# Expert weights of a two-mixture transformer layer: f16 halves stored to DRAM and loaded per tile, in place of a resident copy addressed by a register

## The edit

All halves lie in one SBUF array, 3072 bytes for each partition and expert. The f32 weights are loaded at the beginning, ahead of the first front's stores; the high halves are made in the first front after batches 4, 6 and 8 on ScalarE, the low halves after the same batches on VectorE. After the last front store of the first phase SyncE stores the array (3.1 MB) to DRAM. In each mixture SyncE loads the weights of one expert (393 KB) for each tile into one of five buffers, which take the place of the f32 staging array; the first five loads stand ahead of the first token load. TensorE reads these buffers at addresses fixed at build time and reads no table.

```diff
--- before.py
+++ after.py
@@ -31,6 +31,7 @@
 KR = 3 * GH * HD
 STORES = 16 * 3
 EARLY = (6, 9, 12)
+SPLITS = (4, 6, 8)
 LOADS = 16 * 6
 VC = 2 * HD + 1
 VS = HD + 1
@@ -45,6 +46,9 @@
 SLABS = CAP // TS
 SLAB = 16 * E
 XB = 6
+WB = 5
+W3 = 2 * 2 * HID
+WE = W3 + 2 * HC * P
 YB = 8
 YG = 4
 RW = P + 2
@@ -117,8 +121,7 @@
         ln = sb("ln", [P, 4])
         bo_b = sb("bo_b", [P, P])
         gw = sb("gw", [P, E])
-        w12 = sb("w12", [P, E, 2, 2, HID], F16)
-        w3s = sb("w3s", [P, 2, E, HC, P], F16)
+        w_all = sb("w_all", [P, E, WE], F16)
         ident = sb("ident", [P, P])
         ident16 = sb("ident16", [P, P], F16)
         identb = sb("identb", [P, P], BF16)
@@ -142,6 +145,12 @@
         v_hl = sb("v_hl", [P, RB, T, H, VC], F16)
         zeros = sb("zeros", [P, ZU * RW])
         stage12 = sb("stage12", [P, E, 2, HID])
+        w12 = w_all[:, :, 0:W3].rearrange("p e (w s h) -> p e w s h", w=2, s=2)
+        w3s = w_all[:, :, W3:WE].rearrange("p e (s c d) -> p s e c d", s=2, c=HC)
+        wbuf = stage12[:, :, :, :].rearrange("p a b c -> p (a b c)").bitcast(F16)[:, 0:WB * WE]\
+            .rearrange("p (n c) -> p n c", n=WB)
+        w12b = wbuf[:, :, 0:W3].rearrange("p n (w s h) -> p n w s h", w=2, s=2)
+        w3b = wbuf[:, :, W3:WE].rearrange("p n (s c d) -> p n s c d", s=2, c=HC)
         stage3 = sb("stage3", [P, E, HC, P])
         x_nats = sb("x_nats", [P, XB, 2, RW])
         y_out = sb("y_out", [P, YB, 2, P])
@@ -205,6 +214,7 @@
         upto_n = kst_f[:, 320:384].rearrange("p (a b) -> p a b", a=E)
         of_tile = kst_f[:, 0:NTI * E].rearrange("p (t e) -> p t e", t=NTI)
 
+        w_d = nc.dram_tensor("w_d", [E, P, WE], F16).ap()
         qk_d = nc.dram_tensor("qk_d", [B, P, 6, T * P], F16).ap()
         xs = nc.dram_tensor("xs", [ROWS, RW], F32).ap()
         ys = nc.dram_tensor("ys", [2 * CAP + NTI * TS, P], F32).ap()
@@ -234,9 +244,13 @@
         phases = [dict(shared, n=n, soft=soft, w=0 if soft else 1, back_links=4 if soft else 4,
                        **sems(n, of_soft if soft else of_linear)) for n, soft in enumerate((True, False, True))]
         e_in, last_ctx = sem("e_in"), sem("last_ctx")
+        x_loaded = [sem(f"x_loaded_{i}") for i in range(XB)]
+        w_loaded = [sem(f"w_loaded_{i}") for i in range(WB)]
         mixtures = [dict(**sems(f"m{n}", "x_turn x_hi_in h2f_in x_lo_in up_done silu_in hid_in hid_hi_in hid_lo_in down_done "
                                 "y_in dest_in tabled added add_chain chain"), n=n, e_in=e_in,
-                         x_loaded=[sem(f"x_loaded_m{n}_{i}") for i in range(XB)],
+                         x_loaded=x_loaded, w_loaded=w_loaded,
+                         x_base=[n * len(range(i, NTI, XB)) for i in range(XB)],
+                         w_base=[n * len(range(i, NTI, WB)) for i in range(WB)],
                          y_kept=[sem(f"y_kept_m{n}_{i}") for i in range(YG)],
                          y_got=[sem(f"y_got_m{n}_{i}") for i in range(RING)]) for n in range(2)]
         stored = [sem(f"stored_{n}") for n in range(RB)]
@@ -583,7 +597,7 @@
                 parts = ((0, 0), (0, 1), (1, 0))
 
                 def turn(t):
-                    pe.wait_ge(m["x_loaded"][t % XB], 16 * (t // XB + 1))
+                    pe.wait_ge(m["x_loaded"][t % XB], 16 * (m["x_base"][t % XB] + t // XB + 1))
                     if t >= 2:
                         pe.wait_ge(m["h2f_in"], t - 1)
                     for h in range(2):
@@ -591,7 +605,8 @@
                                                   ident[:, :])
                     ins.then_inc(m["x_turn"], 1)
 
-                def up(t, e):
+                def up(t):
+                    pe.wait_ge(m["w_loaded"][t % WB], 16 * (m["w_base"][t % WB] + t // WB + 1))
                     pe.wait_ge(m["x_lo_in"], t + 1)
                     pe.wait_ge(m["x_hi_in"], t + 1)
                     if t >= 2:
@@ -600,14 +615,13 @@
                         for hc in range(HC):
                             for i, (pw, px) in enumerate(parts):
                                 ins = nc.tensor.matmul(psum[2 * (t % 2) + w][:, hc * TS:(hc + 1) * TS],
-                                                       w12[:, bass.ds(e, 1), w, pw, hc * P:(hc + 1) * P]
-                                                       .rearrange("p a b -> p (a b)"),
+                                                       w12b[:, t % WB, w, pw, hc * P:(hc + 1) * P],
                                                        (x_hi, x_lo)[px][:, t % 2, :],
                                                        start=(hc == 0 and i == 0), stop=(i == 2),
                                                        skip_group_check=True)
                     ins.then_inc(m["up_done"], 1)
 
-                def down(t, e):
+                def down(t):
                     pe.wait_ge(m["hid_hi_in"], t + 1)
                     pe.wait_ge(m["hid_lo_in"], t + 1)
                     if t >= 2:
@@ -618,30 +632,25 @@
                                 o = hc * TS + h * P
                                 ins = nc.tensor.matmul(y_banks[t % 2][:, h * P:(h + 1) * P],
                                                        (hid_hi, hid_lo)[phid][:, t % 2, o:o + P],
-                                                       w3s[:, pw, bass.ds(e, 1), hc, :].rearrange("p a b -> p (a b)"),
+                                                       w3b[:, t % WB, pw, hc, :],
                                                        start=(h == 0 and hc == 0 and i == 0),
                                                        stop=(hc == HC - 1 and i == 2), skip_group_check=True)
                     ins.then_inc(m["down_done"], 1)
 
-                pe.wait_ge(m["tabled"], 1)
                 turn(0)
-                e_of = [None] * NTI
                 for t in range(NTI):
-                    e_of[t] = pe.value_load(tab_e[0:1, t:t + 1], min_val=0, max_val=E - 1)
                     if t + 1 < NTI:
                         turn(t + 1)
-                    up(t, e_of[t])
+                    up(t)
                     if t >= 2:
-                        down(t - 2, e_of[t - 2])
-                        e_of[t - 2] = None
+                        down(t - 2)
                 for t in (NTI - 2, NTI - 1):
-                    down(t, e_of[t])
+                    down(t)
 
             pe.wait_ge(consts, 1)
             for n, ph in enumerate(phases):
                 attention(ph)
                 if ph["soft"]:
-                    pe.wait_ge(w_split, 6)
                     experts(mixtures[n // 2])
 
 
@@ -712,6 +721,8 @@
             def front(ph):
                 for b in range(B):
                     front_step(ph, b)
+                    if ph is phases[0] and b in SPLITS:
+                        split_high(SPLITS.index(b))
                 if not ph["soft"]:
                     carry_out(ph, B - 2)
                     keys_out(ph, B - 1, 1)
@@ -840,8 +851,6 @@
                 front(ph)
                 for b in range(4):
                     iteration(ph, b, place=b, turn=b % 3)
-                    if ph is phases[0] and b:
-                        split_high(b - 1)
                 if ph["soft"]:
                     with sc.Fori(4, B) as b:
                         iteration(ph, b)
@@ -1015,6 +1024,8 @@
                     if ph is phases[0] and b == 4:
                         ve.wait_ge(ph["rstd"], 3)
                     front_step(ph, b)
+                    if ph is phases[0] and b in SPLITS:
+                        split_low(SPLITS.index(b))
 
             def add(m, b, c):
 
@@ -1174,10 +1185,11 @@
 
                 if n < 2:
                     es = slice(4 * n, 4 * n + 4)
-                    ve.wait_ge(w_split, 3)
+                    ve.wait_ge(w_split, 2 * n + 1)
                     nc.vector.tensor_tensor(w12[:, es, :, 1, :], stage12[:, es, :, :], w12[:, es, :, 0, :], ALU.subtract)\
                         .then_inc(w_split, 1)
                 else:
+                    ve.wait_ge(w_split, 2 * n + 1)
                     nc.vector.tensor_tensor(w3s[:, 1, :, :, :], stage3[:, :, :, :], w3s[:, 0, :, :, :], ALU.subtract)\
                         .then_inc(w_split, 1)
 
@@ -1253,16 +1265,12 @@
                     place_of(ph, B - 3)
                     x_step(ph, B - 2)
                 back_context(ph, B - 1)
-                if ph is phases[0]:
-                    split_low(0)
                 back_add(ph, B - 1)
                 if ph["soft"]:
                     choose(ph, B - 2)
                     place_of(ph, B - 2)
                     slots(ph, B - 2)
                     x_step(ph, B - 1)
-                    if ph is phases[0]:
-                        split_low(1)
                     choose(ph, B - 1)
                     place_of(ph, B - 1)
                     slots(ph, B - 1)
@@ -1352,8 +1360,6 @@
                     c.link(nc.vector.tensor_tensor(prob[:, :, 2], prob[:, :, 0], prob[:, :, 1], ALU.mult))
 
```

(20 more changed lines are left out.)

## The program it belongs to

```python
def moe_ff(x, gate_w, w1, w2, w3):                    # in both _L0_ffn_ref calls
    xf = x.reshape(b * t, d)
    scores = xf @ gate_w
    topk_scores, topk_idx = jax.lax.top_k(scores, TOPK)          # 2 of 8 experts
    topk_probs = jax.nn.softmax(topk_scores, axis=-1)
    weight = jnp.sum(jax.nn.one_hot(topk_idx, EXPERTS) * topk_probs[..., None], axis=1)
    h = jax.nn.silu(jnp.einsum('td,edh->eth', xf, w1)) * jnp.einsum('td,edh->eth', xf, w2)
    out_e = jnp.einsum('eth,ehd->etd', h, w3)
    return jnp.einsum('etd,te->td', out_e, weight).reshape(b, t, d)

def _L0_ffn_ref(x, ...):
    h = layernorm(x, ln1_scale, ln1_shift)
    x = x + attention(h, wq, wk, wv, wo, bo)          # causal softmax, 16 heads of 8
    h = layernorm(x, ln2_scale, ln2_shift)
    x = x + moe_ff(h, gate_w, w1, w2, w3)
    return x

x = L0_attn_x                                          # 16 x 256 x 128, f32
x = x + 0.5 * _L0_ffn_ref(_layernorm(x), ...)
x = x + _L0_attn_ref(_layernorm(x), ...)               # causal linear attention
x = x + 0.5 * _L0_ffn_ref(_layernorm(x), ...)          # the same weights as in the first
```

## Where the time went without the edit

| what | value |
|---|---|
| time, median of 3 runs | 1309.8 us (1308.25 to 1311.05) |
| span of the profiled execution | 1311.5 us |
| mean granted TensorE clock | 0.904 |
| TensorE matmul busy | 999.4 us, 76% |
| VectorE busy | 1079.9 us, 82% |
| ScalarE busy | 771.3 us, 59% |
| GpSimd busy | 541.8 us, 41% |
| DMA | 111.56 MB, 85 GB/s on average, 242 GB/s in the busiest of 40 slices |

### One profiled run, no edit

The page is one execution under the profiler, slowest core; times in us unless marked ns, Lnnn a source line. Parts: engine busy times, 40 slices in busy tenths (PEclk is TensorE's granted clock), DMA queues, the critical chain, the costliest instruction groups (busy, mean ns, idle before and its releaser), DMA issues.

```text
span 1311.5 us, 33571 instructions
## 1 busy us (share of the span) xinstructions
PE 999.4 (76%) x11497; PEld 747.4 (57%) x11644; DVE 1079.9 (82%) x2403; ACT 771.3 (59%) x1170; POOL 541.8 (41%) x767
## 2 busy tenths in 40 slices
PE   2789888888746998366788868898888888469980
PEld 2667666666634666245455546676666666346660
DVE  5789999999977887687588878799999999668876
ACT  1369877777734555133465544588777777445550
POOL 3402455546573666210023330014655555636660
PEclk8899999999958999577798878899999999689995
DMA  3573333233302332233221205211110110022326
GB/s 102 173 242 119 97 115 110 71 104 123 97 27 74 89 90 66 84 121 115 71 71 54 61 18 175 70 34 47 48 45 31 49 46 16 30 72 88 91 66 200
DMA packets 146338, 111.56 MB, mean 85 GB/s; under 512 B 15664, under 2 KB 140848, under 8 KB 146224
## 3 DMA queue, kind: packets, MB, share of 16 engines
q1 hardware_dynamic: 124080, 78.70, 20.6%
q0 software_dynamic: 9088, 18.76, 4.0%
q10 hardware_dynamic: 13056, 12.59, 2.8%
HBM read 43.49 MB, written 59.82 MB: 79 GB/s over the span
## 4 chain that ended last, share of the span: by engine, by line
DVE 39%; issue 21%; PE 15%; ACT 10%; POOL 8%; DMA 3%; DVEq 1%; ACTq 1%; SPq 1%; POOLq 0%
DVE negm L1067 8%; POOL ys L1492 4%; DVE negm L1071 3%; DVE p_lo L1330 3%; PE banks L445 3%; ACT pf L884 2%; DVE pf L1337 2%; DVE x_all L1025 2%; DVE p_lo L1079 2%; ACT p_hi L746 2%; PE banks L480 2%; ACT yb L773 1%; DVE p_lo L1083 1%; DVE st L1138 1%; DMA pf<-ys 1%
## 5 line engine op out<-in xcount | busy, mean ns | idle before, releaser
L729 ACT ACTIVATE pf<-banks 128x1536 f32<-128x1536 f32 x128 | 185.8, 1451 | 109.8 <-PE banks L467 108.3
L1079 DVE TENSOR_TENSOR p_lo<-pf,p_hi 128x1536 f16<-128x1536 f32 x128 | 223.8, 1748 | 1.4 <-ACT p_hi L746 1.2
L1492 POOL DMA_INDIRECT ys<-y_out,dest x156 | 149.8, 960 | 117.0 <-ACT y_out L890 92.0
L746 ACT CAST p_hi<-pf 128x1536 f16<-128x1536 f32 x128 | 188.6, 1474 | 2.0
L1443 POOL DMA_INDIRECT xs<-n_all,slot x128 | 164.8, 1288 | 55.0 <-issue 37.8
L1469 POOL TENSOR_SCALAR rs<-mv 128x2 f32<-128x2 f32 x32 | 46.2, 1445 | 325.2 <-DVE mv L1141 269.3
L1067 DVE TENSOR_REDUCE negm<-banks 128x4 f16<-128x1024 f32 x128 | 155.9, 1218 | 17.8 <-PE banks L445 8.7
L467 PEld LDWEIGHTS banks<-ident,negm 128*128 128x128 f16 x1536 | 119.5, 98 | 79.4 <-issue 4.1
L445 PE MATMUL banks<-kst,qst 96*128 96x128 f16 x1536 | 129.8, 221 | 35.8 <-DVE negm L1067 25.5
L460 PE MATMUL banks<-qst,kst 96*128 96x512 f16 x384 | 148.5, 387 | 2.8 <-ACT pf L729 2.8
L467 PE MATMUL banks<-ident,negm 128*128 128x128 f16 x1536 | 149.8, 220 | 0.4 <-issue 0.4
(11 more groups left out here) (208 smaller groups left out, 2460.0 us busy)
## 6 DMA issues: line engine op xcount, KB each, us to landing
xs<-zeros SPq DMA_DIRECT2D x128, 130.0 KB
qk_d<-p_hi ACTq DMA_DIRECT2D x48, 256.0 KB, 2.3
x_nats<-xs SPq DMA_DIRECT2D x78, 130.0 KB
qst<-qk_d SPq DMA_DIRECT2D x192, 48.0 KB
kst<-qk_d SPq DMA_DIRECT2D x48, 192.0 KB
pf<-ys SPq DMA_DIRECT2D x32, 256.0 KB, 3.1
v_hl<-v_all SPq DMA_DIRECT2D x48, 136.0 KB
qk_d<-p_lo SPq DMA_DIRECT2D x96, 64.0 KB, 1.8
```

The lines of the kernel that those rows point to most:

```text
L729: nc.scalar.activation(pf[:, g % 2, :, :, :].rearrange(flat), banks_t[:, :, :].rearrange("p a b -> p (a b)"), ACT.Exp, scale=HD ** -0.5).t ...
L746: nc.scalar.copy(p_hi[:, g % 2, :, :, :].rearrange(flat), pf[:, g % 2, :, :, :].rearrange(flat))\
L1079: nc.vector.tensor_tensor(lo, pf[:, g % 2, :, :, :].rearrange(flat), hi, ALU.subtract)\
L1492: nc.gpsimd.indirect_dma_start(ys, bass.IndirectOffsetOnAxis(ap=dest[:, t % YB, h:h + 1], axis=0), y_out[:, t % YB, h, :], None).then_inc( ...
```

## Timing with the edit

The edit cost 1.1% of the run time.

In the first comparison the changed kernel took 1323.95 us (median of 4 runs, 1319.24 to 1327.59) against 1309.03 us, a ratio of 1.0109 (95% interval 1.0076 to 1.0143). It is slower in both; the forecast was 1317 us. The ratios are the recorded ones and differ a little from the quotients of the medians.

The account below looks back on a forecast made before the run. VectorE and ScalarE, not TensorE, were taken to set the expert stage's pace, so only edges move: front +5, tail -3.8, mixture starts +7, sum +8, giving 1317 us, range 1309 to 1323; slower 0.75.

Parts of the forecast that it names:

- the steady part: Expert stage's 78 tiles: VectorE and ScalarE set the pace, affine steps 3.05 us apart; change counted as 0.
- Taking the register loads off TensorE: Expert stage: shortens only TensorE idle time that costs nothing; 0 for the 78 tiles.
- The forecast's case for the other side: Expert stage: TensorE ends the tile's chain, about 0.2 us idle goes 78 times, near 1302 us; faster 0.13.
- the start of a mixture: Five weight loads ahead of the first token load in the same queue delay it: +3.5 us, twice.
- issue part: Start of each mixture: issuing five more loads delays the first token load by about 2 us.
- the weights' bytes: Start of each mixture: the weights' bytes, 1.6 us each at 242 GB/s, add 1 to 3 us more.
- The front and the tail: First front gains three splits, +5 us; attention tail loses the VectorE subtractions, 3.8 us saved.
- the two terms of the forecast: First front: three 2.28 us splits with a little waiting add about 7.5 us; a 2.0 us stall goes under them.
- VectorE is nearly always busy there: First front: VectorE has little idle time, so the three moved splits lengthen it; +5 us after the stall.
- The stall of 2.0 us: First front: a stall on a DMA that goes under the moved splits, leaving +5 of about 7.5 us.
- The tail's -3.8 us: First attention's tail: without splits holding up GpSimd's normalisation, 3.8 us saved, read from the two attentions' tails.
- Taking ScalarE's copies out of the attention loop: Attention iterations: VectorE hardly ever waits for ScalarE there, so removing the copies gives 0.

Follow-up runs that it names:

- the second comparison: Changed kernel unaltered, 10 runs, on one chip with 31 runs of the kernel before: 1320.35 us, ratio 1.0070 (1.0040 to 1.0099).

## Looking back

### Why the prediction had the direction and the steady part right, and the time too low

The main cause of the slower time is the start of the two mixtures: five weight loads of 393 KB stand ahead of the first token load in SyncE's queue, which is therefore issued 3.8 and 3.4 us later than before. From the last step of the table to VectorE's first affine step it took 6.5 us before and 11.25 and 11.37 us after, together 9.6 us (9.15 us in a second profile of the changed kernel). With only two weight loads left ahead it took 7.9 and 7.4 us, 6.8 us less in all, and the median fell from 1320.35 to 1313.68 us, by 6.7 us.

- **Taking the register loads off TensorE was forecast to give nothing, and gave nothing.** VectorE's affine steps are 3.05 us apart in both kernels; TensorE's busy time in mixture 0 fell from 104.7 to 90.7 us and the stretch took 114.18 and 114.19 us. With fixed addresses as the only change, TensorE's wait for VectorE rose from 1.4 to 22.0 us and the kernel took 1.002 times the time before (0.9992 to 1.0049). In that stage VectorE and ScalarE wait for each other and VectorE never for TensorE. The forecast's case for the other side, 1302 us if TensorE ended the tile's chain, is thereby out.
- **The step that failed is the start of a mixture, a mis-sized term: forecast +3.5 us each, measured +4.8 and +4.9.** The mechanism was right, the size of its issue part wrong. The forecast gave the issue of five loads 2 us, which is what their 5.4 us leave beyond the 3.4 us that the first token load came after the table anyway (before, it waited there for scattered rows to land). But the first weight load is issued 1.22 us after the table's last step begins, the five take 5.17 us, and the token load comes another 0.84 us later: 7.23 us, a delay of 3.8 us in mixture 0 and 3.4 in mixture 1. From the token load's issue to the affine step it took 1.0 and 1.4 us more than before, at the low end of the 1 to 3 us that the forecast gave to the weights' bytes. That those bytes are the reason is not shown: with two loads ahead in place of five, 1.0 and 0.8 us of it stayed. Nearly all that this reordering gave back was issue time, 3.3 us in each mixture.
- **The front and the tail came out near the forecast: +5 and -3.8 us foreseen, +4.3 and -4.6 us measured.** With the splits moved and nothing else, the kernel took the time of before (ratio 1.000, 0.9968 to 1.0032). In the front VectorE's busy time up to the first maximum rose by 6.3 us (46.2 to 52.5) and its idle time fell by 2.0, the two terms of the forecast. That VectorE is nearly always busy there, as the forecast had it, was too strong: before, it worked 22.0 of the 29.1 us from 40 us to the first maximum. The stall of 2.0 us that the forecast put down to a DMA was ended by ScalarE's copy, which itself had waited 3.52 us for a DMA. The tail's -3.8 us was partly luck. It is the difference from the second attention's tail, and that tail, whose code no kernel here changes, took 30.9 to 33.2 us in the six profiles, longest in the one that the forecast used; the first tail gave back 3.7 to 6.1 us in the four profiles with moved splits. In the tail GpSimd's step went from 2.32 us beside a split of 2.28 us to 0.20 us without one. The Trainium skill, "SBUF — State Buffer", section "SBUF: two separate sides", says that VectorE and GpSimd share a pair of ports which one of them holds for a whole instruction, with two SBUF inputs on VectorE, against a step of GpSimd that reads SBUF, as one of the cases. The trace agrees with that: GpSimd's step began 0.02 us after the split, ended 0.06 us after it, and took 0.20 us without one.
- **Taking ScalarE's copies out of the attention loop was forecast at 0, and it was:** 288.73 us with the splits moved alone, 288.39 us before.
- **What the sum left out, put at nothing without a reason, is that code which the change doesn't touch does not take the same time in every execution.** From mixture 0's end through the linear attention to the third front, the changed kernel took 315.25 us at a granted clock of 0.77 in one profile and 308.29 us at 0.81 in another; the kernel before took 309.78 us. The three runs of before that were known to the forecast lay within 3 us of each other; 31 later runs lay between 1302.58 and 1318.05 us. The first four runs of the changed kernel had a median of 1323.95 us, above the forecast's 1309 to 1323 us, ten later ones 1320.35 us, within it.

Of the 11.6 us between the two first profiles, 9.6 are the starts of the mixtures, -0.3 front and tail, 5.5 the untouched stretch with the lower clock, and the rest, -3.2, is small parts. Two of those stay unexplained: both softmax attentions took 1.2 to 1.9 us less in the two profiles of the changed kernel, though the second attention has no change in its code. Starts, front and tail together give 9.3 us in the first profile and 9.5 in the second, and the second comparison timed 9.2 us (5.2 to 13.0, from the ratio 1.0070 of 1309.7). The interval leaves room for a few us beyond them either way. Why the first comparison timed 14.9 us also stays open beyond its one profile.

### What to carry to other kernels

An engine that is busy 105 of 114 us in a stage need not be its bound: before work is taken off the busy one, look for the engines that wait for each other and not for it, here VectorE and ScalarE with 3.05 us per tile. When a stage's operands become loads, steady traffic may be free (83 to 199 GB/s cost nothing here), and the price is paid at the start: put ahead of the first item only the loads that it needs, and count each issue of the queue, the gap ahead of the first and behind the last among them. Three runs that agree don't show how far executions differ: here they lay within 3 us, 31 of the same kernel within 15.5 us.

### What the runs showed of the hardware

The granted TensorE clock over the linear attention was 0.89, 0.89, 0.85, 0.85, 0.85 and 0.81 in six profiles with the same code there, and that stretch took 123.0, 123.0, 125.0, 125.5, 125.6 and 127.3 us in the same order. VectorE's busy time in it was 100.3 to 100.5 us and ScalarE's 69.0 to 69.9, while TensorE's rose from 98.5 us (in the kernel before) to 108.1 (in the changed kernel's first profile). These clocks are means over both levels, 1.2 and 2.4 GHz; what set them is not shown. The same kernel got 0.85 and 0.81, with 125.5 and 127.3 us.

Loading 15 MB of weights in 39 pieces beside the token loads and the scattered stores raised the DMA engines' share in mixture 0 from 0.29 to 0.67, and its 39 affine steps took 115.69 us, before 115.65 us.
